# The first two slots of a two-layer graph attention kernel, reordered, and transposes of the identity before x arrives

### What is the reference?

```python
def layer0(x, W, a, adj):
    h = x @ W
    e = leaky_relu((h @ a[:128, 0])[:, None] + (h @ a[128:, 0])[None, :], 0.2)
    valid = (adj > 0) & (h.sum(axis=1) != 0)[None, :]
    att = where(valid, softmax(where(valid, e, -1e9), axis=1), 0.0)
    L = valid.sum(axis=1)
    top = att.max(axis=1)
    attention = where(att >= 1e-4, att, 0.0) * L[:, None]
    attention = where((top > 1e-4)[:, None], attention, 0.0)
    return elu(h + attention @ h)

def layer1(qs, ks, adj):
    scores = leaky_relu(qs @ ks.T, 0.2)
    attn = softmax(where(adj > 0, scores, -9e15), axis=1)
    return attn @ ks

x = layernorm(x + layer0(x, W, a, adj))
x = layernorm(x + layer1(x, ks, adj))
```

### What was edited?

- The loads of W and a are issued by ScalarE instead of the sync engine. The second adjacency tile is loaded early, into att0T.
- TensorE transposes the identity 14 times before the first group of x and 14 times before the second.
- ScalarE takes the sign of each projection chunk out of PSUM; VectorE turns the signs into the zero mask per quarter, from SBUF. The features are copied out of PSUM by ScalarE instead of VectorE.
- The first tile is masked and bent in quarters. Mask and masked maximum of tile 1 come before the first cut-off, those of tile 2 in slot 0 before its layer norm. Tile 1's bend and exponentials come before and between the copies of slot 0, and slot 1 has an order of its own that is that of the later slots.

```diff
-        first_mask_and_zero = att1T[:, 0:HALF].bitcast(BF16)
...
+        early_mask_and_zero = [att1T[:, k * HALF:(k + 1) * HALF].bitcast(BF16) for k in range(2)]
...
+        adj_second = att0T[:, :].bitcast(I32)
...
@@ -195,17 +203,12 @@
             for c in range(CHUNKS):
                 part = slice(c * PER, (c + 1) * PER)
                 sp.dma_start(x_all[:, part, :], x_blocks[:, part, :]).then_inc(xall_in[c], 16)
-                if c == 0:
-                    sp.dma_start(w_sb[:, 0:D], W).then_inc(small_in, 16)
-                    for i in range(2):
-                        sp.dma_start(a_sb[:, i:i + 1], a[i * D:(i + 1) * D, :]).then_inc(small_in, 16)
             sp.dma_start(adj_sb[:, :], adj_rows[0]).then_inc(adj_in, 16)
+            sp.dma_start(adj_second, adj_rows[1]).then_inc(adj_second_in, 16)
             sp.dma_start(k_all[:, :, :], ks.rearrange("(b p) d -> p b d", p=P)).then_inc(kall_in, 16)
             sp.dma_start(x_sb[0][:, :], x_rows[0]).then_inc(x_in[0], 16)
             sp.dma_start(x_sb[1][:, :], x_rows[1]).then_inc(x_in[1], 16)
             sp.wait_ge(mask_built, 1)
-            sp.dma_start(adj_sb[:, :], adj_rows[1]).then_inc(adj_in, 16)
-            sp.wait_ge(masked0, 2)
             sp.dma_start(adj_sb[:, :], adj_rows[2]).then_inc(adj_in, 16)
...
-                    pe.wait_ge(zero_found, c - 2)
+                    pe.wait_ge(sign_found, c - 2)
...
+            def stay_busy(n):
+
+                for _ in range(n):
+                    pe.transpose(work[:, 2, 0:P], ident[:, :], ident[:, :])
+
             pe.wait_ge(consts_ready, 2)
+            stay_busy(14)
             turn_x(0)
             pe.wait_ge(small_in, 48)
             pe.transpose(wT_ps, w_sb[:, 0:D], ident[:, :]).then_inc(wT_made, 1)
+            stay_busy(14)
             turn_x(1)
             pe.wait_ge(a_one_ready, 1)
...
+            nc.scalar.dma_start(w_sb[:, 0:D], W).then_inc(small_in, 16)
+            for i in range(2):
+                nc.scalar.dma_start(a_sb[:, i:i + 1], a[i * D:(i + 1) * D, :]).then_inc(small_in, 16)
             for c in range(CHUNKS):
                 act.wait_ge(x_turned, c + 1)
                 nc.scalar.copy(xT[:, cols(c)], work[:, (X_AT + c) % SLOTS, :]).then_inc(xT_ready, 1)
             for c in range(D_CHUNKS):
                 act.wait_ge(d_made, c + 1)
+                nc.scalar.activation(zero_cols[:, c * BANK:(c + 1) * BANK], work[:, (D_AT + c) % SLOTS, 0:BANK],
+                                     ACT.Sign).then_inc(sign_found, 1)
                 nc.scalar.copy(d_all[:, c * BANK:(c + 1) * BANK],
                                work[:, (D_AT + c) % SLOTS, BANK:CHUNK]).then_inc(d_ready, 1)
...
             def raise0(f, k):
                 if f == 0:
-                    act.wait_ge(first_bent, k + 1)
+                    act.wait_ge(first_bent, 2 * k + 2)
                 else:
                     act.wait_ge(bent0, f)
                 act.wait_ge(bias0_ready, f + 1)
...
+                else:
+                    act.wait_ge(mask_built, 2)
...
+                else:
+                    act.wait_ge(masked0, 2)
...
+            def keep_h(r):
+                act.wait_ge(h_made, r + 1)
+                lo, hi = r * H_PER, min((r + 1) * H_PER, BLOCKS)
+                if hi - lo == H_PER:
+                    h_part = h_all[:, lo:hi, :].rearrange("p (k b) d -> p k b d", b=3)
+                    s_part = s_all[:, lo:hi].rearrange("p (k b o) -> p k b o", b=3, o=1)
+                    h_from, s_from = h_columns(r, 0, D), h_columns(r, D, D + 1)
+                else:
+                    h_part, s_part = h_all[:, lo:hi, :], s_all[:, lo:hi].rearrange("p (b o) -> p b o", o=1)
+                    h_from, s_from = h_columns(r, 0, D)[:, 0, 0:hi - lo, :], h_columns(r, D, D + 1)[:, 0, 0:hi - lo, :]
+                nc.scalar.copy(s_part, s_from).then_inc(s_ready, 1)
+                nc.scalar.copy(h_part, h_from).then_inc(h_ready, 1)
+
             def k_high_part(c):
                 act.wait_ge(k_turned, c + 1)
                 nc.scalar.copy(kT[:, 0, cols(c)], work[:, K_PLACE[c], :]).then_inc(kT_high, 1)
 
-            first_bend0(0)
-            first_bend0(1)
-            raise0(0, 0)
-            raise0(0, 1)
+            def to_first_slot():
+                for r in range(4):
...
+                    keep_h(r)
+                first_bend0(0)
+                first_bend0(1)
+                keep_h(4)
+                first_bend0(2)
+                keep_h(5)
+                first_bend0(3)
+                raise0(0, 0)
+                raise0(0, 1)
+                bend0(1)
 
             def first_slot():
-                for c in range(CHUNKS):
-                    copy0(0, c)
-                k_high_part(0)
+                raise0(1, 0)
+                copy0(0, 0)
+                copy0(0, 1)
+                raise0(1, 1)
+                copy0(0, 2)
+                copy0(0, 3)
                 elu_exp(0)
-                for c in range(1, CHUNKS):
+                for c in range(3):
                     k_high_part(c)
-                bend0(1)
-                raise0(1, 0)
                 q_high_part(0)
-                raise0(1, 1)
+                k_high_part(3)
+                bend0(2)
                 bend1(0, 0)
                 bend1(0, 1)
-                bend0(2)
+
+            def second_slot():
+                bend1(0, 2)
+                bend1(0, 3)
+                for c in range(CHUNKS):
+                    copy0(1, c)
+                raise1(0, 0)
+                raise0(2, 0)
+                raise1(0, 1)
+                copy1(0, 0)
+                copy1(0, 1)
+                elu_exp(1)
+                copy1(0, 2)
+                raise0(2, 1)
+                q_high_part(1)
+                copy1(0, 3)
+                bend0(3)
+                bend1(1, 0)
+                bend1(1, 1)
...
-                dve.wait_ge(adj_in, 16 * (f + 1))
+                if f == 1:
+                    dve.wait_ge(adj_second_in, 16)
+                else:
+                    dve.wait_ge(adj_in, 16 if f == 0 else 16 * f)
                 if f >= MASKS:
...
             def mask0(f):
                 p = f % 2
+                both = early_mask_and_zero[1] if f == 1 else mask_and_zero
                 dve.wait_ge(mask_built, f + 1)
-                nc.vector.tensor_tensor(mask_and_zero, mask[f % MASKS][:, :], zero_cols[:, :],
-                                        ALU.min).then_inc(zero_masked, 1)
+                nc.vector.tensor_tensor(both, mask[f % MASKS][:, :], zero_cols[:, :], ALU.min).then_inc(zero_masked, 1)
                 dve.wait_ge(zero_masked, f)
...
             def first_mask0(k):
+                both = early_mask_and_zero[0]
                 dve.wait_ge(mask_built, 1)
-                dve.wait_ge(zero_found, (k + 1) * D_CHUNKS // 2)
-                nc.vector.tensor_tensor(first_mask_and_zero[:, half(k)], mask[0][:, half(k)], zero_cols[:, half(k)],
+                dve.wait_ge(zero_found, k + 1)
+                nc.vector.tensor_tensor(both[:, quarter(k)], mask[0][:, quarter(k)], zero_cols[:, quarter(k)],
                                         ALU.min).then_inc(first_masked, 1)
                 dve.wait_ge(first_masked, k + 1)
-                dve.wait_ge(d_ready, (k + 1) * D_CHUNKS // 2)
-                nc.vector.tensor_tensor_reduce(att0[0][:, half(k)], first_mask_and_zero[:, half(k)], d_all[:, half(k)],
+                dve.wait_ge(d_ready, (k + 1) * D_CHUNKS // QUARTERS)
+                nc.vector.tensor_tensor_reduce(att0[0][:, quarter(k)], both[:, quarter(k)], d_all[:, quarter(k)],
                                                1.0, -NO_ROW_MAX, ALU.add, ALU.max,
                                                first_top[:, k:k + 1]).then_inc(first_topped, 1)
 
...
+            def zero_quarter(k):
+                dve.wait_ge(sign_found, (k + 1) * D_CHUNKS // QUARTERS)
+                z = zero_cols[:, quarter(k)]
+                nc.vector.tensor_scalar(z, z, 0.0, -NO_EDGE, ALU.is_equal, ALU.mult).then_inc(zero_found, 1)
...
-            nc.vector.tensor_copy(first_s[:, :], s_ps).then_inc(s_ready, 1)
-            find_zero(0)
-            find_zero(1)
-            build_mask(0)
-            find_zero(2)
-            find_zero(3)
-            first_mask0(0)
-            for c in range(4, D_CHUNKS):
-                find_zero(c)
-            first_mask0(1)
-            dve.wait_ge(first_topped, 2)
-            nc.vector.tensor_tensor(top0[0][:, :], first_top[:, 0:1], first_top[:, 1:2], ALU.max).then_inc(masked0, 1)
-            dve.wait_ge(s_ready, 1)
-            offset0(0)
-            for r in range(H_FILLS):
-                keep_h(r)
-            dve.wait_ge(first_bent, 2)
-            nc.vector.tensor_tensor(absent[0][:, :], first_absent[:, 0:1], first_absent[:, 1:2],
-                                    ALU.add).then_inc(first_counted, 1)
-            threshold0(0)
-            cut(0, 0)
-            cut(0, 1)
```

(105 more changed lines are left out.)

### Where does the old version spend its time?

One profiled execution on the slowest core, in us unless ns is written; L12 is line 12 of the kernel. 1 busy time (PEld: TensorE's weight loads), 2 busy tenths in 40 slices (PEclk: granted clock), 3 DMA queues, 4 the chain that ended last, 5 costly groups with the idle time before them and its releaser, 6 DMA issues.

```text
span 929.4 us, 17647 instructions
## 1 busy us (share of the span) xinstructions
PE 890.7 (96%) x7111; PEld 789.7 (85%) x7111; DVE 758.8 (82%) x1252; ACT 772.6 (83%) x787; POOL 52.0 (6%) x136
## 2 busy tenths in 40 slices
PE   7764999999999999999999999999999999999997
PEld 5653899888888998888889988888899888888986
DVE  3978788898888888988888889888888898888433
ACT  3564888899888888998888888988888889888764
POOL 0000000000000000000000000000000000000000
PEclk9986999999999999999999999999999999999999
DMA  9122222112222221122222211222222112220000
GB/s 290 80 91 94 94 97 94 52 57 89 97 98 97 97 94 54 53 92 97 98 97 95 97 51 50 97 98 97 97 95 97 47 55 97 97 97 6 2 7 6
DMA packets 19537, 76.70 MB, mean 83 GB/s; under 512 B 1920, under 2 KB 14336, under 8 KB 15360
## 3 DMA queue, kind: packets, MB, share of 16 engines
q1 hardware_dynamic: 19456, 75.57, 23.2%
HBM read 73.47 MB, written 2.10 MB: 81 GB/s over the span
## 4 chain that ended last, share of the span: by engine, by line
PE 93%; DVE 3%; issue 1%; ACT 1%; DMA 1%; SPq 0%; POOL 0%; POOLq 0%; DVEq 0%; ACTq 0%
PE work L232 25%; PE bank L331 25%; PE bank L350 24%; PE work L308 6%; PE work L313 6%; PE work L309 6%; PE work L248 1%; PE work L249 1%; DVE att L584 1%; DMA att<-x 1%; DVE att L556 0%; ACT att L425 0%; PE bank L356 0%; PE work L260 0%; DVE adj_sb L551 0%
## 5 line engine op out<-in xcount | busy, mean ns | idle before, releaser
L232 PE MATMUL work<-ident,att 128*128 128x128 f32 x2080 | 246.1, 278 | 23.9 <-ACT att L455 13.1
L232 PEld LDWEIGHTS work<-ident,att 128*128 128x128 f32 x2080 | 236.8, 143 | 31.1 <-issue 22.4
L350 PE MATMUL bank<-k_all,att1T 128*128 128x128 f32 x2048 | 237.5, 275 | 0.0
L331 PE MATMUL bank<-h_all,att0T 128*128 128x128 f32 x2048 | 234.3, 275 | 0.0
L350 PEld LDWEIGHTS bank<-k_all,att1T 128*128 128x128 f32 x2048 | 233.9, 192 | 0.1
L331 PEld LDWEIGHTS bank<-h_all,att0T 128*128 128x128 f32 x2048 | 231.7, 192 | 0.0
L638 DVE CUSTOM_DVE_ANT_0 att<-att,mask 128x1024 f32<-128x1024 f32 x128 | 156.7, 1225 | 28.2 <-ACT att L455 22.4
L455 ACT ACTIVATE att<-work 128x1024 f32<-128x1024 f32 x128 | 131.1, 1025 | 32.3 <-PE work L313 32.3
L467 ACT COPY att1T<-work 128x1024 f32<-128x1024 f32 x128 | 126.0, 1012 | 30.1 <-PE work L232 30.1
L584 DVE SCALAR_TENSOR_TENSOR att<-att,cut 128x2048 f32<-128x2048 f32 x64 | 147.4, 2344 | 0.0
L556 DVE CUSTOM_DVE_ANT_0 att<-adj_sb,d_all 128x4096 f32<-128x4096 bf16 x31 | 137.2, 4425 | 1.1
(11 more groups left out here) (85 smaller groups left out, 428.1 us busy)
## 6 DMA issues: line engine op xcount, KB each, us to landing
adj_sb<-adj SPq DMA_DIRECT2D x32, 2048.0 KB, 8.4
att<-x SPq DMA_DIRECT2D x4, 512.0 KB, 6.0
x_sb<-x SPq DMA_DIRECT2D x32, 64.0 KB, 7.4
out<-x SPq DMA_DIRECT2D x32, 64.0 KB, 1.5
w_sb<-W SPq DMA_DIRECT2D x1, 64.0 KB, 3.9
a_sb<-a SPq DMA_DIRECT2D x2, 0.5 KB, 3.8
k_all<-ks SPq DMA_DIRECT2D x1, 0.5 KB, 15.6
```

Of the source, the lines that this page charges most:

```text
L232: mm = pe.transpose(work[:, n % SLOTS, b * P:(b + 1) * P], source(c * PER + b), ident[:, :])
L331: mm = pe.matmul(acc0, att0T[:, k * P:(k + 1) * P], h_all[:, k, :], start=(k == 0), stop=(k == BLOCKS - 1))
L350: mm = pe.matmul(acc1, att1T[:, k * P:(k + 1) * P], k_all[:, k, :], start=(k == 0), stop=(k == BLOCKS - 1))
```

### What were the times without the change?

| view | value |
|---|---|
| time, median of three | 931.74 us |
| profiled execution, time and span | 931.15 us, 929.4 us |
| busy in the span, TensorE / VectorE / ScalarE | 890.7 / 758.8 / 772.6 us |
| share of TensorE in the chain that ended last | 93% |
| chain of waits: slot 1's transposes of tile 1 start | 86.20 us |

### What happened to the run time?

The kernel now needs 1.8% less time.

The kernel after takes 914.95 us, the median of four runs (913.37 to 915.04), against 931.35 us before (930.26 to 932.53). The ratio is 0.982, with a 95% interval of 0.9803 to 0.9837: 16.4 us faster. The profiled executions have spans of 913.2 and 929.4 us. VectorE is busy 750.0 us instead of 758.8, ScalarE 780.9 instead of 772.6, TensorE 890.5 instead of 890.7.

What follows compares the result with a forecast made beforehand. The prediction took TensorE as the limit from the second slot on. Tile 1's transposes 17 us earlier, less 2 to 3 us given back, net 14.5: 931.74 - 14.5 = 917.2 us; predicted 917, range 910 to 923.

Steps and rivals of the forecast that it cites:

- TensorE is the limit from the second slot on: From the second slot on, TensorE is busy for all 26.6 us of a slot; only earlier tile 1 transposes move the end.
- The gap ahead of tile 1's transposes is a chain: TensorE's 13.06 us idle before 86.20: score chunks wait behind ScalarE's 3.71 us bend, which waits for VectorE's tile 2 masking until 81.0.
- The feature copies on ScalarE are a price: First slot: five copies of 0.95 us and a short one go to ScalarE, ahead of the first exponentials, as a cost.
- The prelude gives 2.5 to 3 us by a busy TensorE: Before the projections: a busy TensorE shrinks the four groups of first transposes, so projections begin 2.5 to 3 us earlier.
- Tile 1's transposes 17 us earlier: Start of the second slot: tile 1's transposes start near 69 to 70 us instead of 86.20, 17 us earlier.
- slot 1 gives 2 to 3 back: In tile 1's slot: VectorE enters some 2.5 us further behind than before, so 2 to 3 us are lost again.

### Why the time was right, and three steps were not

The main cause of the 16.4 us is VectorE, which set the pace of the first two slots. The change gave its idle time in the first slot to work that used to come later, and took work off it. The whole gain needs both. With the new order but the feature copies back on VectorE the kernel took 922.6 us, about half of the gain; with the copies and signs on ScalarE but the old order 932.1 us, no gain; with both 914.95 us, against 931.35 us before. Of the steps taken back one at a time, the place of tile 2's mask and masked maximum is worth most: with these back behind tile 1's cut, and ScalarE's bend of tile 2 back behind two score chunks, the kernel took 928.9 us, and VectorE idled 9.79 us while TensorE transposed and summed the first tile. The early masking of tile 1, the quarters and slot 1's new order were not taken back on their own.

- **TensorE is the limit from the second slot on, so only an earlier second slot counts: right.** From slot 2's transposes to the end all eight kernels need 814.5 to 814.6 us, before, after and in the six experiments; the whole difference is when they start (114.84 us before, 98.72 after).
- **The gap ahead of tile 1's transposes is a chain from VectorE's late masking of tile 2 over ScalarE's bend: right.** TensorE idled 13.06 us there and does not after. The chain had to be shortened at VectorE: with only ScalarE's bend moved behind the score chunks the gap went, but the kernel still took 928.9 us, as TensorE then waited 5.06 and 3.57 us for work that followed VectorE. What the forecast did not name: tile 2's masked maximum also frees the buffer for the next adjacency tile. That load was issued at 81.09 us before and at 56.77 after, and with only the bend moved VectorE waited 2.70 us for it. One detail was misread: of tile 1's four groups of transposes only three waited until 86.20, the first ran at 72.11.
- **The feature copies on ScalarE are a price: wrong in sign.** The first cut does start later than before, by 4.0 us and not 2.5 (43.14 against 39.18). But ScalarE's exponentials are through at 41.9 us and VectorE's masked maximum of tile 1, now ahead of the cut, at 42.4, so the copies on ScalarE hold up nothing that VectorE does not hold up as long. Put back on VectorE, ahead of tile 1's masking, they held it for 8.0 us (5.3 of copies, 2.7 of waits for TensorE's last features), and the kernel took 922.6 us, 7.7 more than with them on ScalarE. The forecast priced the copies where they went, and left out what they had cost on the engine that sets the pace.
- **The prelude gives 2.5 to 3 us by a busy TensorE: wrong.** The projections start 1.9 us earlier (12.13 against 14.05), but not by the transposes of the identity: without them they start at 12.01 us and the kernel takes 915.0 us. The loads of W and a no longer stand between the first two groups of x; with these loads moved back, and without the identity, the projections start at 13.93. And even that was worth next to nothing at the end: 915.3 us. The later start was made good before tile 1's transposes (72.21 against 72.16), as TensorE ran the first tile's transposes (5.46 us against 6.53) and the first scores sooner at its full rate. Whether it would be each time is not shown.
- **Tile 1's transposes 17 us earlier, of which slot 1 gives 2 to 3 back, as VectorE enters it behind: two errors that cancel, so that the total came near in part by luck.** The transposes were put at 69 to 70 us and start at 72.16, so the three groups that had waited come 13.2 us earlier and not 17. Then nothing is given back: TensorE is busy for all 26.6 us of slot 1, and 2.9 us more are gained there. Before, TensorE came out of 13.06 us of idle time with a granted clock of 0.50 from 86.2 to 91.5 us, that is its 1.2 GHz level, and 24 transposes took 5.35 us; after, 32 take 3.66 us at 1.00, as TensorE comes to them from the scores without a pause. 13.2 + 2.9 = 16.1 us, where the forecast had 17 - 2.5 = 14.5.

The Trainium skill says on the page "TensorE: Matmul & The Clock Gate" (What's actually happening) that "the default state is throttled, and activity releases the throttle". The trace agrees for the transposes behind the gap, with the 0.50 and 1.00 above.

The signs took work off VectorE as well. Before, VectorE read eight chunks of 512 columns from PSUM, 0.69 us each; after, it reads four quarters of 1024 bf16 columns from SBUF, 0.43 us each: 5.5 us against 1.7. The Trainium skill's page "VectorE: DVE Perf Modes" (Why PSUM operands drop a tier) says that an fp32 operand in PSUM keeps VectorE at one element per cycle, while sources in SBUF can go faster. The two durations fit that, but the operand's type changed together with its memory, so they do not show which of the two did it. What the signs are worth alone was not measured.

### What carries over to other kernels?

Find the engine that sets the pace of the start-up, and lay its work out over the waits that it has there: work taken off it counts only if something else is ready to run in the gap, and a new order counts only as far as the engine has gaps. An idle gap of another engine, however long, can be a mere sign of the first one's backlog; move the one instruction that it waits for and see whether the wait comes back. A microsecond gained early is not one gained at the end, so follow it to the next point at which the engines meet.

### What did the runs show of the hardware that was not expected?

- Transposes on x in the prelude take 0.24 us each (1.91 us for 8), though the record grants TensorE a clock of 1.00 from 0 to 14 us; later ones take 0.11 us (3.66 us for 32) at 1.00. In the first microseconds the durations tell the rate, the column does not.
- 14 transposes of the identity ahead of the first group did not change its time: 1.91 us for 8 with them, 1.94 without. The next 14 then took 1.69 us instead of 3.25.
- How long the 32 transposes behind the first cut take does not follow from the idle time ahead of them. After 12.33 us of idle TensorE they took 6.53 us in the kernel after (granted clock 0.55) and 5.46 us with the loads of W and a on the sync engine and no identity (0.66); after 3.7 us they took 5.04 us in the kernel before (0.72) and 6.35 us with only ScalarE's bend moved (0.57). Why the rate came back at different times was not tried.
